# First loads of a graph, LSTM and expert kernel: rows in two transfers, and graph weights and adjacency on ScalarE's queue

## The edit

SyncE issues the rows in two transfers of 256 KB in place of four of 128 KB, with two semaphores, and goes on to the first LSTM weights. Behind the bias row ScalarE issues the first half of the graph weights, the adjacency, and the second half of the graph weights, which has a semaphore of its own. These three issues stand ahead of ScalarE's table load.

```diff
-        x_loaded = sems("x_loaded", GB)
+        x_loaded = sems("x_loaded", GB // PAIR)
...
+        gw1_loaded = sem("gw1_loaded")
...
         @block.sync
-            for b in range(GB):
-                js = slice(KT * b, KT * b + KT)
-                sp.dma_start(x_nat[:, js, :], x_v[:, js, :]).then_inc(x_loaded[b], 16)
-                if b == 1:
-                    sp.dma_start(gw[:, :], gnn_w_d[:, 0:2 * P]).then_inc(gw_loaded, 16)
-            sp.dma_start(adj[:, :], adjT_d).then_inc(adj_loaded, 16)
+            for u in range(GB // PAIR):
+                js = slice(PAIR * KT * u, PAIR * KT * u + PAIR * KT)
+                sp.dma_start(x_nat[:, js, :], x_v[:, js, :]).then_inc(x_loaded[u], 16)
             load_weight(sp, "ih1").then_inc(lw_loaded[0], 16)
...
         # TensorE, t
-                    pe.wait_ge(x_loaded[b], 16)
+                    pe.wait_ge(x_loaded[b // PAIR], 16)
...
         # TensorE, z
+                    pe.wait_ge(gw1_loaded, 16)
                     pe.wait_ge(gnn_act[b], 2)
...
         # ScalarE, load
                     act.dma_start(gb_row[0:1, :], gnn_w_d[0:1, 2 * P:4 * P]).then_inc(gb_loaded, 16)
+                    act.dma_start(gw[:, 0:P], gnn_w_d[:, 0:P]).then_inc(gw_loaded, 16)
+                    act.dma_start(adj[:, :], adjT_d).then_inc(adj_loaded, 16)
+                    act.dma_start(gw[:, P:2 * P], gnn_w_d[:, P:2 * P]).then_inc(gw1_loaded, 16)
...
         # VectorE, ls
-                    dve.wait_ge(x_loaded[u], 16)
+                    dve.wait_ge(x_loaded[u // PAIR], 16)
```

## The computation

```python
def reference(x, adj, Wg0, bg0, Wg1, bg1, Wih, Whh, bih, bhh, router_w, router_b, W1, b1, W2, b2):
    # x: [32, 256, 128] f32, adj: [256, 256]
    x = x + gnn(layernorm(x))
    x = x + ffn(layernorm(x))      # 32 experts, top 1, hidden width 32
    return x

def gnn(x):
    h = relu(einsum('ts,bsh->bth', adj, x @ Wg0 + bg0))
    h = relu(einsum('ts,bsh->bth', adj, h @ Wg1 + bg1))
    for p in range(1, 5):          # LSTM over windows of p tokens; its last state replaces the window's last token
        ...
    return h
```

## Where the time went without the edit

| | before |
|---|---|
| time, median of 3 runs | 91.66 us (91.3 to 91.81) |
| the profiled execution's own time | 91.54 us |
| its span (slowest core, core 1) | 89.8 us |
| spans of all cores | 87.9 to 89.8 us |
| TensorE busy | 82.5 us, 92% of the span |
| VectorE / ScalarE / GpSimd busy | 76% / 59% / 33% |
| HBM read | 4.42 MB |
| transfers of the rows, issue to landing | 2.4 us least, 3.3 median, 4.7 most |
| graph weights (128 KB), issued at 1.64 us | 3.9 us to landing |
| adjacency (256 KB), issued at 3.05 us | 5.2 us to landing |

### Profiler output for the unedited kernel

How to read it: one execution, slowest core, us unless ns; L and a number is a source line. 1 busy time by engine, 2 the same in 40 slices (tenths; PEclk the granted TensorE clock), 3 DMA queues, 4 the chain that set the end, 5 groups by cost and what they waited for, 6 DMA issues and landing times.

```text
span 89.8 us, 1695 instructions; the slowest of 8 cores (87.9 to 89.8 us)
## 1 busy us (share of the span) xinstructions
PE 82.5 (92%) x521; PEld 72.2 (80%) x521; DVE 68.6 (76%) x193; ACT 52.8 (59%) x123; POOL 30.1 (33%) x72
## 2 busy tenths in 40 slices
PE   4997999999999976999999999999999999999970
PEld 1457998989878856899798799999888798899850
DVE  1327832559776898938999999799898999999960
ACT  2434524999967896079995922984767604415320
POOL 7073910264983604912839605030000030000000
PEclk9999999999999999569999999999999999999999
DMA  1889999632110000000000000010000000100101
GB/s 35 117 220 250 302 266 305 249 91 65 51 35 0 0 0 4 0 0 0 0 7 0 0 0 0 9 57 0 0 0 4 0 0 0 62 4 0 58 0 58
DMA packets 4430, 5.05 MB, mean 56 GB/s; under 512 B 869, under 2 KB 3142, under 8 KB 4422
## 3 DMA queue, kind: packets, MB, share of 16 engines
q1 hardware_dynamic: 4420, 4.95, 19.6%
q10 hardware_dynamic: 2, 0.00, 0.0%
HBM read 4.42 MB, written 0.52 MB: 55 GB/s over the span
## 4 chain that ended last, share of the span: by engine, by line
PE 77%; DVE 9%; DMA 5%; issue 4%; SPq 2%; ACT 1%; DVEq 0%
PE bank L702 11%; PE bank L658 7%; DMA x_nat<-in_x_nat 5%; PE bank L543 4%; PE bank L544 4%; PE bank L669 4%; PE bank L545 4%; PE bank L768 4%; PE bank L586 4%; PE bank L595 4%; PE bank L772 3%; PE bank L769 3%; DVE bank L1100 3%; PE bank L796 3%; PE bank L792 3%
## 5 line engine op out<-in xcount | busy, mean ns | idle before, releaser
L889 ACT ACTIVATE gact<-bank,gbias 128x256 f32<-128x256 f32 (+1 forms) x52 | 22.2, 493 | 7.0 <-PE bank L692 4.7
L911 ACT ACTIVATE hm_hi<-bank 128x512 fp32r<-128x512 f32 x16 | 9.4, 594 | 8.8 <-DVE bank L1100 7.7
L1100 DVE SCALAR_TENSOR_TENSOR bank<-bank,b,ohT 128x256 f32<-128x256 f32 x32 | 13.7, 484 | 0.7 <-ACT ohT L903 0.7
L702 PE MATMUL bank<-hf,lw_whole 128*128 128x256 f32 (+1 forms) x40 | 10.8, 413 | 0.1
L768 PE MATMUL bank<-xn2T_hi,ew_hi 128*128 128x256 f32 x32 | 9.3, 312 | 1.5 <-issue 1.3
L938 DVE SCALAR_TENSOR_TENSOR hm_lo<-bank,hm_hi 128x512 fp32r<-128x512 f32 x16 | 10.6, 680 | 0.1
L449 POOL TENSOR_TENSOR ve<-mv,eps 128x2 f32<-128x2 f32 x8 | 1.7, 208 | 22.1 <-DVE mv L947 22.1
L792 PE MATMUL bank<-hm_hi,ew_hi 128*128 128x256 f32 x32 | 8.8, 298 | 0.1
L702 PEld LDWEIGHTS bank<-hf,lw_whole 128*128 128x128 f32 x40 | 7.2, 190 | 2.0 <-issue 0.3
L895 ACT ACTIVATE tc<-cell 128x256 f32<-128x256 f32 (+1 forms) x15 | 6.3, 436 | 3.9 <-DVE cell L1007 3.0
L769 PE MATMUL bank<-xn2T_hi,ew_lo 128*128 128x256 f32 x32 | 8.5, 286 | 0.0
(11 more groups left out here) (125 smaller groups left out, 207.3 us busy)
## 6 DMA issues: line engine op xcount, KB each, us to landing
lw_whole<-in_lstm_w SPq DMA_DIRECT2D x4, 256.0 KB, 7.6
lw_raw<-in_lstm_w SPq DMA_DIRECT2D x3, 256.0 KB, 7.1
ew_raw<-in_expert_w SPq DMA_DIRECT2D x33, 16.0 KB, 9.1
x_nat<-in_x_nat SPq DMA_DIRECT2D x4, 128.0 KB, 3.3
xT<-in_xT SPq DMA_DIRECT2D x1, 512.0 KB, 7.8
ew_raw<-in_expert_w SPq DMA_DIRECT2D x1, 512.0 KB, 8.4
out_x<-x_nat SPq DMA_DIRECT2D x4, 128.0 KB, 1.9
adj<-in_adjT SPq DMA_DIRECT2D x1, 256.0 KB, 5.2
```

Source lines behind the costliest of these rows:

```text
L702: nc.tensor.matmul(gate_ps(k, i, q), lw_whole[:, w, q * P:q * P + P], hf[:, u // 2, 0:N], start=False, stop=True).then_inc(gate_ready[k], 1)
L889: nc.scalar.activation(gact[:, BUFFER[k], q, 0:N], gate_ps(k, i, q), ACT.Tanh if q == G_ else ACT.Sigmoid, bias=gbias[:, b:b + 1]).then_in ...
L911: nc.scalar.activation(to[i % NHM][:, 0:QP * BLOCK], mid_bank(k, j)[:, :], ACT.Relu).then_inc(hm_ready, 1)
L1100: last = nc.vector.scalar_tensor_tensor(out=o, in0=o, scalar=b1[:, at:at + 1], in1=ohT[:, cols(k)], op0=ALU.add, op1=ALU.mult)
```

## Expected

The prediction took the head to be bound by waiting for the last quarter of the rows, landing at 7.29 us; the sixteen products would start near 6.1 instead of 7.79, so 91.66 - 1.7 = 90.0 us, range 89.3 to 90.9.

## On the chip

Run time went up by 3.6%.

The changed kernel is slower: 94.32 us (median of 4 runs, 94.0 to 94.49) against 91.54 us for the kernel before on the same chip; the ratio is 1.036, with an interval of 1.025 to 1.047. Its profiled execution took 94.30 us, with a span of 92.5 us. The first thing to read is how the cores differ. Before, the spans lay within 87.9 to 89.8 us; now they are spread over 4 us, and the slowest sets the time.

The account below looks back on a forecast made before the run.

Parts of the forecast that it names:

- The rows land at 5.1 to 5.5 us: Head, SyncE's second row transfer: issued at about 1.2 us instead of 2.58, landing at 5.1 to 5.5 rather than 7.29.
- The centred weight, multiplied near 5.5 as before, becomes the last input: Head, TensorE: the centred weight, near 5.5 us as before, replaces the last rows as the last input.
- the sharing of the engines: Row landing: weights and adjacency, beside the rows on another queue, take perhaps 0.5 us more.
- The rest of the transposes (about 0.4 us) follow: Head, TensorE: the remaining transposes, about 0.4 us, come after the centred weight and before the sixteen products.
- the sixteen products start near 6.1: Head, TensorE: the sixteen centred products start near 6.1 us instead of 7.79, a gain of 1.7 us.
- ScalarE's table load ends at 4.3: ScalarE: three more issues of about 0.45 us; table load from about 3.0 to 4.3, ahead of the first copy at 4.94.
- The adjacency by 7.7 us: Second product stage: the adjacency must land by about 7.7 us; before, it landed at 8.25 and was needed at 9.4.
- the first LSTM weights near 7.5: First LSTM weights: issued 1.9 us earlier, landing near 7.5 us; ScalarE waited for them until 9.17 before.
- The shift of the head is kept to the end: Whole kernel: later loads also move forward, so TensorE's chain keeps the 1.7 us shift to the end.
- The way to the other side that I named: Shared DMA engines: rows, half weights, adjacency finish late together, adjacency or LSTM weights near 9.5 us; 91.8 us; slower: 0.04.

## Afterwards

### Why the prediction was wrong

The forecast was 90.0 us, with a gain of 1.7 us over 91.66, and the kernel took 94.32 against 91.54.

The main cause of the loss: the first half of the graph weights (64 KB, wanted by TensorE ahead of six of the eight transposes and of all the sixteen centred products) went onto a second queue while SyncE's queue, now free of them and of the adjacency, issued the LSTM weights and all that follows 1.9 us earlier, at 1.65 us. The half weights landed 4.4 to 6.4 us after issue, at 6.1 to 8.1 us of the span, where the whole weights used to land 2.7 to 4.3 us after issue. With SyncE's later loads held back until the half weights were there, and nothing else changed, they landed after 3.5 to 3.8 us on all eight cores, and the kernel was back at 1.004 times the time before (1.000 to 1.009).

The late landing cost more than its own delay. On core 6, the slowest, it was only 0.45 us later than the landing of the last rows before, but the centred weight and all but two of the transposes stood behind it (0.95 us more), and the wait cost TensorE its full clock (1.39 us more). The working stands below.

The Trainium skill states in DMA: Bandwidth & Descriptors, "Issuing engines are not separate DMA queues", that transfers started by different engines run on the same 16 DMA engines and interleave, so that a second issuing engine saves only issue time. That the two queues bear on each other, this case's counts show: on core 6 the second had moved 0.01 MB by 5 us beside the first's LSTM loads, and 0.28 MB without them.

Step by step, what the prediction said and what was measured:

- The rows land at 5.1 to 5.5 us, it said. Right, or better: both row transfers took 2.8 to 4.3 us, and the second landed at 4.4 to 5.5. Alone, the rows in two transfers gave a ratio of 0.989 (0.975 to 1.004), no difference that can be told from zero.
- The centred weight, multiplied near 5.5 as before, becomes the last input. This is the step that failed. It did become the last input, but at 6.22 to 8.23 us. The prediction kept its old time without a reason, and charged the sharing of the engines to the rows alone, with 0.5 us. It was also read on one core, the slowest: before the change the weights landed at 4.3 to 6.0 us over the cores, and on three cores (0, 2 and 7) TensorE already waited for them, 0.41 to 0.96 us. The sharing put the landing 1.7 us later on the best core (4.4 us after issue against 2.7) and 2.1 us later on the worst (6.4 against 4.3).
- The rest of the transposes (about 0.4 us) follow, and the sixteen products start near 6.1. They started at 7.57 to 9.74 us. This term too was too small. TensorE's list has the centred weight ahead of six of the eight transposes, so that 1.29 us lie between the landing of the weights and the products at full clock (core 0: 6.58 and 7.87); the kernel before had the same 1.29 on core 0 (5.80 and 7.09). Even where SyncE's later loads were held back and the half weights landed at 5.1 to 5.5, the products started at 6.52 to 7.39.
- Not foreseen at all: the wait costs TensorE its full clock. Core 6 had reached it, had no product for 2.70 us, and then ran at a granted clock of 0.50 (1.2 GHz), and the sixteen products took 2.62 us in place of 1.79. On cores 1, 3, 4 and 5 the clock had not risen when the wait began (0.63 us for each of the two bias products, where core 6 needed 0.41 and 0.38), and the sixteen products took 2.21 to 3.41 us. With nine idle products in the wait all cores ran at full clock from the centred weight on, and the kernel took 93.28 us. The Trainium skill, TensorE: Matmul & The Clock Gate, "Part 1: The HAM clock gate", has half clock as the idle state and activity as what releases it; this case's trace agrees, with 0.50 granted on core 6 after the 2.70 us.
- ScalarE's table load ends at 4.3, ahead of its first copy. Right: 4.37, and the copy started at 4.93.
- The adjacency by 7.7 us, the first LSTM weights near 7.5: the adjacency landed at 7.1 to 10.5 us and the first LSTM weights at 6.3 to 7.9 (before: 8.6 to 9.5). Neither held the chain of waits, since TensorE was late itself.
- The shift of the head is kept to the end. The mechanism held, with the other sign: from the first LSTM product to the end six cores took 71.9 to 72.1 us, as five did before, so the delay of the head went through whole.
- The way to the other side that I named had the engines' sharing right, and the half weights among the late loads, but took the adjacency or the LSTM weights, near 9.5 us, for what would hold TensorE, and priced it at 91.8 us; what held it was the 64 KB of the half weights.

The sum for core 6, the slowest: its first LSTM product moved from 16.48 to 19.29 us, by 2.81. The sixteen products started 1.96 us later (9.74 against 7.78) and took 0.83 longer (2.62 against 1.79); together these are 2.79. Of the 1.96, only 0.45 is the later landing of the last load: the half weights at 7.89, where the last rows had landed at 7.44. From there to the products it is now 1.85 us and was 0.34. Core 0 needs 1.29 for the same work at full clock (the centred weight and six transposes), so 0.95 is the work that now stands behind the last load and 0.56 the half clock. With the 0.83 of the sixteen products the half clock cost core 6 1.39 us, half of the whole. Its span grew by more, from 88.4 to 92.5, with the second stretch at half clock near 40 us. The span of the slowest core grew from 89.8 to 92.5, by 2.7 us, which is the 2.8 us of the times.

Moving only one of the loads did not help. With the adjacency alone moved there, the graph weights, unchanged on SyncE's queue, landed 4.4 to 5.4 us after issue and the kernel took 93.82 us (ratio 1.025); with the weights there and the adjacency back, 94.02 (1.027); with the half weights back and the adjacency and the second half there, the weights were in time but the second transfer of rows took up to 7.2 us, 94.37 (1.029). And the loads cannot simply be held: where SyncE waited, the products started at 6.52 to 7.39 us, but the expert weights came late on all eight cores, and what was won was given back.

What stays open: how the loads hinder each other, since core 6 moved only 67 GB/s over both queues between 4 and 5 us, while its half weights waited; why the same load is 2 us later on one core than on another in the same run; and what decides which of the shared loads comes last.

### What to carry to other kernels

In this kernel the order of issue on the one queue worked as a priority (the whole graph weights landed 2.7 to 4.3 us after issue), and the second queue took it away (4.4 to 6.4 us for half of them): a small load that everything waits for then runs beside bulk that nobody needs yet. Before a first load is moved to another queue, write down what will be under way beside it when it runs, and price the critical load, not the bulk, for the sharing. Then read from the engine's list what stands behind that load and would wait with it. With eight cores and a late load that varies from core to core, the worst core sets the time, and a wait that leaves TensorE idle may cost a stretch at half clock on top.

### What the runs showed of the hardware

- A second queue may get almost nothing at first: 13 packets against 322 between 1.7 and 5 us on core 6, with its 64 KB issued at 1.71, and 55 to 119 against 324 to 434 on the other cores. It was no even split.
- What such a wait does to TensorE's clock differs from core to core: core 2 of the changed kernel multiplied the centred weight only at 8.23 us and still ran its sixteen products in 1.79 us, while core 3, at 6.78, needed 2.40. Both had run their bias products ahead of the wait at half clock (0.63 us each), but core 2 came out of the wait at full clock (0.46 us for the centred weight) and core 3 did not (0.77).
- The granted clock in the list of cores can miss it: core 4 is listed at 1.000, but its sixteen products took 3.41 us, against 1.79 at full clock. The durations are the safer reading.
